# Quantised weights written to fp8 by two engines in turn

### What does this kernel compute?

```python
def _weight_quant(w):
    scale = 1.0 / jnp.clip(jnp.mean(jnp.abs(w)), 1e-05)
    wq = jnp.clip(jnp.round(w * scale), -1.0, 1.0) / scale
    return w + jax.lax.stop_gradient(wq - w)

def _bitlinear(x, w):
    return jnp.einsum('bsi,oi->bso', _act_quant(x), _weight_quant(w))
...
gate = jax.nn.silu(_bitlinear(x, w_gate))       # weights 1024 x 4096
up = _bitlinear(x, w_up)
return _bitlinear(gate * up, w_down)
```

### What was edited?

Even chunks are now written to fp8 by ScalarE (`q_put`, an activation that adds -BIG), behind its own pass for the chunk two later; odd chunks stay with VectorE. `q8[0]` belongs to ScalarE and `q8[1]` to VectorE. GpSimd waits for the one or the other by the chunk's parity, and the last waits follow.

```diff
-        one_c, big_c = cf[:, 0:1], cf[:, 302:303]
+        one_c, big_c, nbig_c = cf[:, 0:1], cf[:, 302:303], cf[:, 303:304]
...
+            def wait_q8(i):
+                gp.wait_ge(v_q8 if i % 2 else s_q8, i // 2 + 1)
+
             def refill(i):
                 if i + NSTG < NCHUNK:
-                    gp.wait_ge(v_q8, i + 1)
+                    wait_q8(i)
                     stage(8 + NCHUNK + i + NSTG, chunk_src(i + NSTG))
 
             def put(i):
-                gp.wait_ge(v_q8, i + 1)
+                wait_q8(i)
                 gp.dma_start(out=chunk_dst(i), in_=q8[i % 2][:]).then_inc(q_q8[i % 2], 16)
...
                 sc.activation(stg[j % NSTG][:], stg[j % NSTG][:], AF.Identity, bias=big_c,
                               scale=wsc[:, i // 32:i // 32 + 1]).then_inc(s_rw, 1)
+                if i >= LAG and i % 2 == 0:
+                    q_put(i - LAG)
                 qn[0] += 1
                 qn[1] += 1
+
+            def q_put(i):
+                sc.wait_ge(v_rw, i + 1)
+                if i >= 2:
+                    sc.wait_ge(q_q8[0], 16 * (i // 2))
+                sc.activation(q8[0][:], stg[(8 + NCHUNK + i) % NSTG][:], AF.Identity,
+                              bias=nbig_c, saturate=False).then_inc(s_q8, 1)
...
+                if n + 1 == Q0 + len(QNT_TILES):
+                    q_put(NCHUNK - LAG)
                 qn[1] = 0
...
                 v.tensor_scalar(w, w, BIG - 1.0, BIG + 1.0, ALU.max, ALU.min).then_inc(v_rw, 1)
-                if i >= 1:
+                if i % 2 == 0 and i >= 2:
                     q_end(i - 1)
                 qn[0] += 1
...
-                            v.wait_ge(v_q8, NCHUNK)
+                            v.wait_ge(v_q8, NCHUNK // 2)
+                            v.wait_ge(s_q8, NCHUNK // 2)
```

More of the change, by code:

```diff
@@ L156, in build @@
         v_wv, v_abs, v_acc, v_thr, v_q8 = [S("v_" + k) for k in ("wv", "abs", "acc", "thr", "q8")]
-        v_vb, v_rw, s_rw = [S(k) for k in ("v_vb", "v_rw", "s_rw")]
+        v_vb, v_rw, s_rw, s_q8 = [S(k) for k in ("v_vb", "v_rw", "s_rw", "s_q8")]
         p_w, p_r, p_args, p_k, p_b, p_v, p_o, p_sc, p_kv, p_far, p_av, p_var, p_wsum = [
```

### Where does the old version spend its time?

One profiled execution on the slowest core, in us unless ns is written; L12 is line 12 of the kernel. 1 busy time (PEld: TensorE's weight loads), 2 busy tenths in 40 slices (PEclk: granted clock), 3 DMA queues, 4 the chain that ended last, 5 costly groups with the idle time before them and its releaser, 6 DMA issues.

```text
span 2481.6 us, 43290 instructions; the slowest of 8 cores (2459.8 to 2481.6 us)
## 1 busy us (share of the span) xinstructions
PE 2212.9 (89%) x15746; PEld 1168.7 (47%) x15746; DVE 1540.6 (62%) x2740; ACT 960.4 (39%) x1534; POOL 173.2 (7%) x304
## 2 busy tenths in 40 slices
PE   3488888888887777878999999999999999999998
PEld 1355555555554444554444444444444444444443
DVE  4677877887777788865545454545454545454542
ACT  3266666656676566662212121212121212121210
POOL 1011111111221222210000000000000000000000
PEclk9699998999988888988999999999999999999999
DMA  9967776664766675585231312121222222222221
GB/s 188 153 172 179 196 187 179 191 188 108 181 180 164 181 190 168 179 254 151 48 73 43 73 43 72 44 68 47 64 51 64 51 64 52 62 52 59 56 60 42
DMA packets 300769, 284.07 MB, mean 114 GB/s; under 512 B 240912, under 2 KB 245264, under 8 KB 300560
## 3 DMA queue, kind: packets, MB, share of 16 engines
q1 hardware_dynamic: 262992, 155.46, 26.7%
q0 software_dynamic: 37568, 125.85, 18.6%
HBM read 184.79 MB, written 46.14 MB: 93 GB/s over the span
## 4 chain that ended last, share of the span: by engine, by line
PE 67%; DVE 10%; DMA 7%; issue 6%; ACT 4%; DVEq 3%; ACTq 2%; SPq 1%; POOL 0%; POOLq 0%
PE ps L1235 33%; PE ps L1246 18%; PE ps L981 4%; PE ps L996 4%; DVE mix L673 2%; DVE bst L640 1%; PE ps L1037 1%; ACTq L476 1%; PE ps L1147 1%; DMA d<-q 1%; DMA stg<-wvt 1%; DMA stg<-wdt 1%; PE ps L1016 1%; PE ps L1065 1%; DVEq L641 1%
## 5 line engine op out<-in xcount | busy, mean ns | idle before, releaser
L559 ACT ACTIVATE sil<-ps,dqg 128x512 f32<-128x512 f32 x256 | 175.7, 689 | 894.4 <-PE ps L1235 893.0
L1235 PE MATMUL ps<-wg_s,hqT 128*128 128x512 fp8e4 x2048 | 483.8, 379 | 3.3 <-DVE xres L780 1.8
L1235 PE MATMUL ps<-wu_s,hqT 128*128 128x512 fp8e4 x2048 | 483.8, 379 | 0.0
L1246 PE MATMUL ps<-wd_s,gqT 128*128 128x512 fp8e4 x2048 | 448.7, 380 | 7.1 <-DMA gqT<-gqb 7.1
L914 DVE SCALAR_TENSOR_TENSOR gu<-ps,dqu,sil 128x512 f32<-128x512 f32 x256 | 192.0, 750 | 313.6 <-PE ps L1235 231.9
L1246 PEld LDWEIGHTS ps<-wd_s,gqT 128*128 128x128 bf16 x2048 | 200.6, 98 | 250.1 <-issue 9.5
L1235 PEld LDWEIGHTS ps<-wg_s,hqT 128*128 128x128 bf16 x2048 | 199.8, 98 | 246.7 <-issue 7.3
L1235 PEld LDWEIGHTS ps<-wu_s,hqT 128*128 128x128 bf16 x2048 | 200.4, 98 | 241.6
L981 PE MATMUL ps<-Ww,mix 128*128 128x512 bf16 x512 | 161.2, 473 | 114.5 <-DVE sf L755 78.5
L673 DVE SCALAR_TENSOR_TENSOR mix<-dx,cf_s,xT 128x256 bf16<-128x256 bf16 x512 | 214.2, 480 | 2.7 <-PE ps L981 0.4
L941 DVE SCALAR_TENSOR_TENSOR x<-ps,dqd,x 128x1024 f32<-128x1024 f32 x32 | 41.1, 1284 | 248.0 <-PE ps L1246 248.0
(11 more groups left out here) (109 smaller groups left out, 2644.2 us busy)
## 6 DMA issues: line engine op xcount, KB each, us to landing
stg<-wgt POOLq DMA_DIRECT2D x64, 512.0 KB, 6.1
stg<-wut POOLq DMA_DIRECT2D x64, 512.0 KB, 6.6
stg<-wdt POOLq DMA_DIRECT2D x64, 512.0 KB, 5.4
xin<-x SPq DMA_DIRECT2D x32, 512.0 KB, 7.1
xres<-x SPq DMA_DIRECT2D x32, 512.0 KB, 7.5
x<-xres SPq DMA_DIRECT2D x32, 512.0 KB, 4.0
x<-x SPq DMA_DIRECT2D x32, 512.0 KB, 4.1
out<-x SPq DMA_DIRECT2D x32, 512.0 KB, 3.2
```

Of the source, the lines that this page charges most:

```text
L559: sc.activation(sil[fc % 2][:], bank(fc % 2), AF.Silu, scale=dqg[:, g % 2:g % 2 + 1]).then_inc(s_sil, 1)
L1235: i = t.matmul(bank(b), hqT[g % 2][:, kc, :], w[:, kc, fc * 512:(fc + 1) * 512], start=(kc == 0), stop=(kc == 7))
L1246: i = t.matmul(bank(4 + hf), gqT[:, kc, :], wd[:, kc, hf * 512:(hf + 1) * 512], start=(kc == 0), stop=(kc == 31))
```

### How fast was the old version?

| what | value |
|---|---|
| time, median of 3 runs | 2484.66 us (2482.75 to 2486.31) |
| profiled execution | 2483.11 us, span of its slowest core 2481.6 us |
| busy: TensorE, VectorE, ScalarE, GpSimd | 2212.9, 1540.6, 960.4, 173.2 us |
| chain that ended last | PE 67%, DVE 10%, DMA 7%, ACT 4%; `DMA d<-q` alone 1% |
| VectorE's fp8 writes, L607 | 96 from 580.1 to 1109.2 us, median 689 ns |
| ScalarE's chunk passes, L391 | 96 from 570.9 to 1101.7 us, median 1234 ns |

### What was expected?

While weights are quantised, ScalarE's chain bounds the end of the first half, VectorE the second half and tail. About 1.2 us a tile over eight tiles gave +9.5 us: 2494 us, 8 in 10 between 2480 and 2510.

### Did it help?

Slower: a run takes 0.99% more time than it did.

The changed kernel takes 2506.64 us against 2483.7 us, by medians; the ratio is 1.0099, with an interval of 1.0072 to 1.0127. Each median is over six runs, one of them in a slower state, and the ratio leaves such runs out. The kernel is slower, as forecast, by 22.9 us where 9.5 was forecast. The profiled execution took 2518.5 us, the span of its slowest core is 2517.0 us.

What follows compares the result with a forecast made beforehand.

Steps and rivals of the forecast that it cites:

- ScalarE's pass in slot 2 delays the first product with k by 1.2 us: Pass behind slot 2 of a quantising tile lies on ScalarE's chain: about +1.2 us until the first product with k.
- Only a part of VectorE's spared writes comes back in the second half: Three spared writes, 1.9 us, before the tail; slot 4's pass delays the next `ek`, leaving the tile about 0.5 us behind.
- The store of chunk 7 comes later by one store and one refill, +0.7 us: In the tail, ScalarE's late chunk 6 puts one store and one refill (0.55, 0.53 us) between: +0.7 us.
- VectorE already waits 1.49 us for that store before the change: In the tail, before the change, VectorE waits 1.49 us for a store before it can refill its fp8 buffer.
- Eight tiles alike: Quantising tiles 7 to 14: about 1.2 us a tile over eight tiles, +9.5 us in all.
- The other side: ScalarE's passes fit idle stretches; second-half savings come whole, 1.9 us times eight, about 2470 us; faster by over 0.2%: 0.16.

### Why was the prediction right, and too small?

**The main cause.** The kernel is slower because ScalarE writes chunk 6 of a tile only after the layer norm and its pass for chunk 8. GpSimd takes its transfers in the order of the chunks, so the store and the 512 KB refill of chunk 6 go out just ahead of the store of chunk 7, which lands behind the refill; VectorE has one buffer for odd chunks, so it waits for that store before it can write chunk 9, with the attention's work behind it in its queue. That wait grew from 0.38 to 4.72 us in tiles 7 to 12. With the store of chunk 7 merely put ahead of the refill, all else as changed, the kernel took 2484.93 us, 1.0006 of the one before (0.998 to 1.0031). With chunk 6 written by ScalarE before the layer norm, and as many passes, it took 2482.84 us. With nothing moved to ScalarE, but chunk 6's store held about as late, it took 2502.29 us, 1.006 of it (1.0039 to 1.0082).

The steps of the prediction follow; a tile handles its twelve chunks in slots 0 to 11, of which 9 to 11 are its tail.

**ScalarE's pass in slot 2 delays the first product with k by 1.2 us.** Right: the stretch from slot 2 to that product grew from 9.58 to 10.59 us, and with this one write back on VectorE it was 9.52 and the kernel took 2500.18 us in place of 2506.64.

**Only a part of VectorE's spared writes comes back in the second half, so the tile is 0.5 us behind at slot 9.** Right in kind, a little too dark: from the first product with k to the clamp in slot 9 the tile gained 1.05 us (19.86 + 11.95 = 31.81 before, 20.36 + 10.40 = 30.76 after). That pays for slot 2's 1.01 us, and the tile is level at slot 9.

**The store of chunk 7 comes later by one store and one refill, +0.7 us.** This is the step that failed, in its size; the path was right. The sum took GpSimd's issue time of the two (0.55 and 0.53 us) for what they cost. In fact the store was issued no later: a mean of 13.08 us after the next tile's start in tiles 7 to 12, 13.82 before. It left out that the store then lands with the refill ahead of it: a median of 6.55 us from issue to landing over all eight tiles, against 3.96 before; in tiles 7 to 12, where the wait is, it landed 2.6 us later (20.39 against 17.82). And it did not count that whatever VectorE had gained before the wait is given up at the wait: it was ready for the buffer 2.0 us earlier (15.77 against 17.81). From slot 9 to the last residual add the tile grew from 6.91 to 10.91 us, although one fp8 write fewer stands in it.

**VectorE already waits 1.49 us for that store before the change.** That was one tile of one core. Over the eight cores and tiles 7 to 12 the wait before was a mean of 0.38 us, and in 29 of the 48 tails it was under 0.05 us: VectorE came to its buffer at 17.81 us, on average just as the store landed (17.82).

**Eight tiles alike.** Wrong: there are six. The wait needs the layer norm ahead of ScalarE's write, which tiles 13 and 14 do not have; there the wait was 0.30 and 1.47 us before, 0.29 and 2.30 after. Where 1.2 us a tile was forecast, the six periods from tile 8's start to tile 14's are 4.14 us longer each (72.98 against 68.84); that makes 24.8 us, and the whole stage grew by 24.9.

**The other side: ScalarE's passes fall into idle stretches and 1.9 us a tile come through, 2470 us.** It did not come, even with the wait gone: with chunk 6 written in ScalarE's idle stretch ahead of the layer norm the kernel took 2482.84 us, 0.9986 of the one before (0.9959 to 1.0012). There the tile was 1.1 us shorter up to slot 9 and 0.4 us from there to the last residual add, and slot 2 took 1.0 us of that back. Over the whole tile 0.6 us came through (68.33 against 68.95), which the time is too noisy to show.

**The order of refill and store.** The Trainium skill, "DMA: Bandwidth & Descriptors", section "Two DMAs through the same engine are not ordered", says that within one queue of one DMA engine descriptors start in order, but that a later one may complete before an earlier one has finished its write. The trace after fits the first part without showing it, since it tells landings and not starts: the refill released ScalarE at 754.09 us, the store issued after it released VectorE at 754.47.

### What carries over to other kernels?

Before moving work between engines, follow each item on to whatever takes the items in order: here a transfer queue kept the order of the chunks, so one item on an engine that was busy with something else held back all behind it, those of the other engine too. Price a transfer behind another by its landing, with the one ahead of it included, not by its issue. And where a small store frees a buffer that is waited for, issue it ahead of large loads whose reader can wait: here ScalarE waited for the refill as long in either order (4.17 and 4.54 us), at no cost to the time, and the order alone was worth 22 us (2506.64 against 2484.93).

### What did the runs show of the hardware?

A 128 KB store landed in a median of 2.2 us where GpSimd's queue had nothing large ahead of it (chunk 5 before), and in 6.95 us (5.3 to 10.0) where a 512 KB load had been issued half a microsecond earlier (chunk 7 after, tiles 7 to 12). The load is not all of the difference: with only the store of chunk 6 just ahead of it, chunk 7's took 3.65 us in the same tiles, and what holds it back there was not tested. ScalarE's pass that writes fp8 took a median of 1.14 us (1.13 to 1.26), the one of the same 128x1024 form that writes f32 1.23 us (1.22 to 1.42), and VectorE's fp8 write 0.69 us.
